# Asking for the second output block at unit 7, ahead of both loads of new values

## The chip, the cores and the metric

The kernel runs on one Trainium2 chip, the same program on all 8 NeuronCores. Each core has its own four sequences of the batch and its own copy of the instructions; no core waits for another, but they read the weights and caches from shared memory. The metric is the device time of the slowest core in microseconds (us). Before the change it is 205.49 us, the median of 3 runs (205.22 to 206.51).

## The reference, cut to what matters

Four residual layers on x of shape (32 sequences, 32 tokens, 512): two low-rank adapters, an expert layer, and attention with a paged cache. Nearly all of the time is in the attention:

```python
q = rope(rmsnorm(x @ Wq.T))        # 32 heads of 128
k = rope(rmsnorm(x @ Wk.T))        # 8 key heads of 128
v = x @ Wv.T
kc = k_cache[block_table]           # 512 cached keys per sequence and key head
vc = v_cache[block_table]
scores = q . concat(kc, k) * SCALE  # masked to the sequence's length
o = softmax(scores) . concat(vc, v)
x = x + o @ Wo.T                    # Wo: 512 x 4096
```

All is float32. Matrix products whose rounding matters are made of three products of a high and a low part (float32r), so keys, queries and the output weights are each split into `hi` and `lo`.

## The kernel before

**Units.** One core has 4 sequences and 8 key heads, so 32 units; unit s is sequence s // 8 and key head s % 8, with 128 query rows (32 tokens by 4 heads) and 544 keys (512 cached, 32 new). TensorE's loop over s (line 1006) runs scores(s), turns the probabilities of unit s - 2, makes values(s - 3), the product with the cached and new values, and turns the keys of unit s + 2. values(n) adds 1 to the semaphore `pv_done`, which so counts the units whose values are used up.

**Weights.** The attention's weights come in 20 blocks of 1 MB: 2 for keys, 2 for values, 8 for queries (blocks 0 to 11, the projections before the units), and 8 for the output (blocks 12 to 19, used after the units). They live in a ring of four buffers `w_in` and four `w_more`. "The first output block" is block 12, "the second" block 13.

**SyncE (SP)** issues all block loads in order (line 295). Its instructions come strictly one after another, so a wait holds up what stands behind it. For the first four output blocks it waits on `pv_done` (line 301). Between them it issues the loads of new values (line 287): the 32 rows of new values of a sequence are copied from `v_tok` into the free part of the value buffer that this sequence will use. There are two such buffers, so the load for sequence b (b = 2 or 3) has to wait until sequence b - 2 is used up: `pv_done` of 8 and of 16. The order before is: block 12 (4 units done), new values of sequence 2 (8), block 13 (9), new values of sequence 3 (16), block 14 (21), block 15 (23).

**GpSimd (POOL)** goes through a loop over s of its own (line 389). In it: it issues the gathers of cached keys (sequence 2 at s = 6, sequence 3 at s = 15) and values (sequence 2 at s = 12, sequence 3 at s = 20), each 2 MB; it copies the 32 new keys of unit s into the buffers that scores(s) reads (`place_new_keys`, lines 360 and 361, TensorE waits for it on `kn_placed`); and for s = 13 to 20 it first makes one of eight high parts of the output weights (`split_high_ahead`, line 352). Splits 0 to 3 read block 12, splits 4 to 7 read block 13. Split 4 is at s = 17, and it waits for block 13 to have landed. Each split also waits until the probabilities of unit s - 4 are normalised. The new keys of unit 17 are placed behind split 4.

**VectorE (DVE)** per unit: low part of the keys (line 757), the row minimum of the masked scores (line 721), normalisation (lines 731 and 733), low part of the output (line 739). Once in each sequence's turn it builds a mask (line 710); the last one is at s = 15 of its loop. **ScalarE (ACT)** per unit: high part of the keys, exponentials, copies out of PSUM.

Of the kernel before, what the change touches and what calls it, by code (L numbers as in the profile page):

```python
# [26 lines left out]
HQ, HK = 32, 8  # L27
# [8 lines left out]
NPRO = KB + VB + QB  # L36
# [3 lines left out]
SPLIT_FROM = HK * (B - 1)  # L40
# [37 lines left out]
def build(nc, a, out):  # L78
    with ExitStack() as ctx:
# [3 lines left out]
        def sem(name):  # L83
            return ctx.enter_context(nc.semaphore(name))
# [32 lines left out]
        def place(name, shape, dt=F32):  # L117
# [90 lines left out]
        pt_copied, pv_done, o_hi_done, o_lo_done = (  # L208
            sem("pt_copied"), sem("pv_done"), sem("o_hi_done"), sem("o_lo_done"))
# [23 lines left out]
        def block_home(m):  # L233

            return w_more[:, m - WRING] if WRING <= m < 2 * WRING else w_in[:, m % WRING]

        def block_ready(m):

            if WRING <= m < 2 * WRING:
                return more_ready[m - WRING], 16  # L240
            return w_ready[m % WRING], 16 * max(m // WRING, 1)
# [8 lines left out]
        def w_low_ready(eng, c):  # L250
            if on_pool[c]:
                eng.wait_ge(w_lo_pool, sum(on_pool[:c + 1]))
            else:
                eng.wait_ge(w_lo_dve, c + 1 - sum(on_pool[:c + 1]))
# [18 lines left out]
        @block.sync  # L273
        def _(sp):
            sp.dma_start(ids[:], a["ids"]).then_inc(ids_in, 16)
            sp.dma_start(x_t[:], a["x_t"]).then_inc(x_in, 16)
            sp.dma_start(w0b[:], a["l0_b"]).then_inc(w0b_in, 16)
            sp.dma_start(w0a[:], a["l0_a"]).then_inc(w0a_in, 16)

            sp.dma_start(w2b[0:R2], a["l2_b"]).then_inc(w2b_in, 16)  # L280
            sp.dma_start(w2a[:], a["l2_a"]).then_inc(w2a_in, 16)
            sp.dma_start(norm_w[:], a["norms"]).then_inc(norm_in, 16)

            sp.wait_ge(exp_in[0], 16 * B)
            sp.dma_start(w2[:], a["l2_w"]).then_inc(w2_in, 16)

            def load_new_values(b):
                sp.wait_ge(v_copied, VB)
                sp.wait_ge(v_padded, b % 2 + 1)
                if b >= 2:  # L290

                    sp.wait_ge(pv_done, HK * (b - 1))
                sp.dma_start(v_buf[b % 2][0:S, VCH], v_tok[S * b:S * (b + 1)]).then_inc(vn_in[b], 16)

            for m in range(NPRO + OB):
                if m == WRING:

                    sp.wait_ge(l1_done, 1)
                elif NPRO <= m < NPRO + WRING:

                    sp.wait_ge(pv_done, (HK // 2, HK + 1, SPLIT_FROM - 3, SPLIT_FROM - 1)[m - NPRO])
                old = m - (WRING if m >= NPRO else 2 * WRING)
                if 0 <= old < NPRO:

                    sp.wait_ge(proj_done, old + 1)
                elif old >= NPRO:

                    for c in range(KC * (old - NPRO + 1) - 2, KC * (old - NPRO + 1)):
                        w_low_ready(sp, c)
                sp.dma_start(block_home(m), a["l3_w"][m]).then_inc(block_ready(m)[0], 16)  # L310
                if m == NPRO - 1:
                    load_new_values(0)
                    load_new_values(1)
                if m in (NPRO, NPRO + 1):
                    load_new_values(m - NPRO + 2)

            for h in range(2):
                cols = slice(DM // 2 * h, DM // 2 * (h + 1))
                sp.wait_ge(y_copied, h + 1)
                sp.dma_start(out[:, cols], out_sb[:, cols]).then_inc(out_stored, 16)  # L320
            sp.wait_ge(out_stored, 32)
# [774 lines left out]
```

## Time and profile before

| | |
|---|---|
| median of 3 runs | 205.49 us (205.22 to 206.51) |
| the profiled execution's own time | 206.18 us |
| its span, slowest core (core 0) | 204.4 us |
| spans of the 8 cores | 204.4, 202.5, 201.8, 203.7, 203.2, 203.0, 201.5, 203.2 us |
| granted TensorE clock, mean of each core | 0.997 to 1.000 |
| TensorE matmul busy, core 0 | 183.3 us, 90% of the span |
| moved by DMA, core 0 | 45.41 MB, mean 222 GB/s |

The span runs from the first to the last instruction of a core; the execution's time is 1.78 us more than the longest span. Busy times overlap between engines. A timeline row gives start, duration, engine, line and operation, and in brackets how long the engine had been idle and what ended that.

### The profile page before, as it was taken

What the parts mean: (1) busy time and instruction counts of PE and PEld (TensorE: products, weight loads), DVE (VectorE), ACT (ScalarE), POOL (GpSimd) and SP (SyncE); (2) the same over time, 40 slices, a digit from 0 to 9 for tenths busy, and PEclk for the clock granted to TensorE, in tenths of its full rate; (3) what the DMA queues carried; (4) which work ended last, traced back from release to release, by engine and by line L of the source; (5) the groups of instructions that cost most, each with busy time, mean ns of one, the idle gap of its engine ahead of it and who ended that gap; (6) DMA issues with size and microseconds to landing.
All of it is one profiled execution on the core that took longest, in us unless ns stands there. A gap on an engine that the chain in (4) does not pass through costs nothing.

```text
span 204.4 us, 3469 instructions; the slowest of 8 cores (201.5 to 204.4 us)
## 1 busy us (share of the span) xinstructions
PE 183.3 (90%) x1156; PEld 150.2 (73%) x1156; DVE 126.4 (62%) x342; ACT 115.3 (56%) x307; POOL 59.7 (29%) x119
## 2 busy tenths in 40 slices
PE   4521989999999999899999999899999999999994
PEld 3510258444434556798899999899999999999993
DVE  1060033390599899779786778858767777247770
ACT  2006010352566657875786777677787776557761
POOL 4760010021022275351201532541365450002220
PEclk9999999999999999999999999999999999999998
DMA  6999799999999719969793399806514826004601
GB/s 100 308 307 349 220 324 322 332 334 354 348 330 350 258 48 301 282 242 327 239 266 156 109 293 314 332 20 204 221 27 184 319 95 205 3 0 167 244 0 51
DMA packets 6768, 45.41 MB, mean 222 GB/s; under 512 B 960, under 2 KB 1472, under 8 KB 2912
## 3 DMA queue, kind: packets, MB, share of 16 engines
q1 hardware_dynamic: 4416, 24.13, 36.1%
q0 software_dynamic: 2192, 20.97, 31.1%
q8 instruction: 9, 0.15, 0.3%
q10 hardware_dynamic: 144, 0.10, 0.2%
q14 instruction: 7, 0.06, 0.1%
HBM read 44.41 MB, written 0.26 MB: 219 GB/s over the span
## 4 chain that ended last, share of the span: by engine, by line
PE 58%; DVE 6%; issue 3%; ACT 2%; ACTq 0%; DVEq 0%
PE ps L818 44%; PE ps L959 7%; PE ps L931 6%; DVE sm L721 2%; DVE qo_lo L745 1%; PE ps L912 1%; DVE k_lo L757 1%; DVE r_out L699 1%; ACT pr L494 1%; ACT k_hi L485 0%; ACT qo_hi L476 0%; DVE stat L680 0%; DVE r_cos L669 0%; DVE stat L685 0%; ACT r_out L567 0%
## 5 line engine op out<-in xcount | busy, mean ns | idle before, releaser
L818 PE MATMUL ps<-pt,v_buf 128*128 128x128 f32 x320 | 41.0, 276 | 0.0
L818 PEld LDWEIGHTS ps<-pt,v_buf 128*128 128x128 f32 x320 | 38.2, 192 | 0.2 <-issue 0.2
L757 DVE TENSOR_TENSOR k_lo<-ps,k_hi 128x512 fp32r<-128x512 f32 x32 | 22.1, 690 | 18.3 <-ACT k_hi L485 18.3
L818 PE MATMUL ps<-w_in,x_t 128*128 128x512 f32 x64 | 28.8, 593 | 0.0
L503 ACT COPY pt<-ps 128x640 f32<-128x640 f32 x32 | 22.2, 693 | 11.5 <-PE ps L959 11.3
L263 POOL TENSOR_TENSOR w_lo<-w_in,w_hi 128x512 fp32r<-128x512 f32 x11 | 14.5, 1322 | 38.8 <-ACT w_hi L520 27.7
L494 ACT ACTIVATE pr<-sm,sm_min 128x544 f32<-128x544 f32 x32 | 24.1, 753 | 1.9 <-DVE sm_min L721 1.7
L452 ACT ACTIVATE sq_out<-ps 128x128 f32<-128x128 f32 x40 | 11.1, 277 | 23.6 <-PE ps L818 22.7
L818 PE MATMUL ps<-k_hi,qo_hi 128*128 128x288 f32 x64 | 21.4, 335 | 2.9 <-DVE sm_min L721 1.1
L721 DVE CUSTOM_DVE_ANT_0 sm<-ps,mask 128x544 f32<-128x544 f32 x32 | 22.9, 717 | 1.3 <-PE ps L818 0.8
L959 PE MATMUL ps<-consts_sb,pr 128*128 128x128 f32 x160 | 22.7, 273 | 0.0
L818 PEld LDWEIGHTS ps<-w_in,x_t 128*128 128x128 f32 x64 | 11.6, 191 | 11.9 <-issue 11.9
L931 PE MATMUL ps<-consts_sb,k_buf 128*128 128x128 f32 x128 | 19.1, 273 | 0.0
L485 ACT CAST k_hi<-ps 128x512 fp32r<-128x512 f32 x32 | 18.4, 575 | 0.7 <-PE ps L931 0.7
L818 PE MATMUL ps<-k_hi,qo_lo 128*128 128x288 f32 x64 | 18.4, 288 | 0.0
L818 PE MATMUL ps<-k_lo,qo_hi 128*128 128x288 f32 x64 | 18.4, 287 | 0.0
L959 PEld LDWEIGHTS ps<-consts_sb,pr 128*128 128x128 f32 x160 | 18.2, 140 | 0.2
L733 DVE TENSOR_SCALAR pr<-pr,row_inv 128x544 f32<-128x544 f32 x32 | 16.3, 509 | 1.1
L509 ACT CAST qo_hi<-ps 128x128 fp32r<-128x128 f32 x32 | 8.5, 265 | 14.2 <-PE ps L818 14.1
L931 PEld LDWEIGHTS ps<-consts_sb,k_buf 128*128 128x128 f32 x128 | 15.0, 141 | 1.1 <-issue 1.1
L263 DVE TENSOR_TENSOR w_lo<-w_in,w_hi 128x512 fp32r<-128x512 f32 x21 | 13.3, 693 | 3.6 <-ACT w_hi L520 3.6
L818 PEld LDWEIGHTS ps<-k_hi,qo_hi 128*128 128x128 f32 x64 | 12.1, 189 | 4.7 <-issue 3.1
(102 smaller groups left out, 321.8 us busy)
## 6 DMA issues: line engine op xcount, KB each, us to landing
w_in<-in_l_w SPq DMA_DIRECT2D x16, 1024.0 KB, 12.3
w_more<-in_l_w SPq DMA_DIRECT2D x4, 1024.0 KB, 21.2
w<-in_l_w SPq DMA_DIRECT2D x1, 1024.0 KB, 7.4
v_buf<-v_tok SPq DMA_DIRECT2D x4, 128.0 KB, 12.5
w2a<-in_l_a SPq DMA_DIRECT2D x1, 320.0 KB, 6.1
x_t<-in_x_t SPq DMA_DIRECT2D x1, 256.0 KB, 3.1
w0b<-in_l_b SPq DMA_DIRECT2D x1, 256.0 KB, 5.0
w0a<-in_l_a SPq DMA_DIRECT2D x1, 256.0 KB, 5.4
```

What stands on the lines that cost most here:

```text
L263: ops.tensor_tensor(w_lo[:, q % 2, chunk(part)], w_in[:, (NPRO + q) % WRING, chunk(part)], w_hi[:, q % 2, chunk(part)].bitcast(F32), ALU.s ...
L452: nc.scalar.activation(sq_out[:], ps[:, PROJ[m], tile(h)], ACT.Square, accum_out=stat[:, n % 2, SQ, h:h + 1]).then_inc(sq_done, 1)
L485: nc.scalar.copy(k_hi[:, s % 2, 0:L], ps[:, KT_BANK[s]]).then_inc(k_hi_done, 1)
L494: nc.scalar.activation(pr[:, s % 2, 0:KEYS], sm[:, s % 2], ACT.Exp, bias=sm_min[:, s % 2:s % 2 + 1], scale=-1.0, accum_out=row_sum[:, s % ...
L503: nc.scalar.copy(pt[:, s % 2], ps[:, PT_A:PT_B + 1].rearrange("p b n -> p (b n)")[:, 0:KPAD]).then_inc(pt_copied, 1)
L509: nc.scalar.copy(unit(qo_hi, s), ps[:, O_BANK, 0:P]).then_inc(o_hi_done, 1)
L721: nc.vector.tensor_tensor_reduce(out=sm[:, p], in0=ps[:, 0:2].rearrange("p b n -> p (b n)")[:, SC:SC + KEYS], in1=mask[:, b % 2], scale=-S ...
L733: nc.vector.tensor_scalar(pr[:, p, 0:KEYS], pr[:, p, 0:KEYS], row_inv[:, p:p + 1], None, ALU.mult).then_inc(p_normed, 1)
L757: nc.vector.tensor_tensor(k_lo[:, s % 2, 0:L], ps[:, KT_BANK[s]], k_hi[:, s % 2, 0:L].bitcast(F32), ALU.subtract).then_inc(k_lo_done, 1)
L818: return nc.tensor.matmul(o, lhsT, rhs, start=start, stop=stop)
L931: ins = nc.tensor.transpose(ps[:, KT_BANK[s], tile(c)], k_buf[b][:, c, tile(k)], ident)
L959: ins = nc.tensor.transpose(o, pr[:, s % 2, tile(c)], ident)
```

## The change

Block 13 is asked for when 7 units are used up in place of 9, and ahead of the load of new values of sequence 2. The loads of new values of sequences 2 and 3 keep their own waits (8 and 16 units) and now both stand behind block 13. The order after is: block 12 (4), block 13 (7), new values of sequence 2 (8), new values of sequence 3 (16), block 14 (21), block 15 (23). No other engine's instructions change.

```diff
@@ the loop over blocks on SyncE @@
                 elif NPRO <= m < NPRO + WRING:
 
-                    sp.wait_ge(pv_done, (HK // 2, HK + 1, SPLIT_FROM - 3, SPLIT_FROM - 1)[m - NPRO])
+                    sp.wait_ge(pv_done, (HK // 2, HK - 1, SPLIT_FROM - 3, SPLIT_FROM - 1)[m - NPRO])
...
                 if m == NPRO - 1:
                     load_new_values(0)
                     load_new_values(1)
-                if m in (NPRO, NPRO + 1):
-                    load_new_values(m - NPRO + 2)
+                if m == NPRO + 1:
+                    load_new_values(2)
+                    load_new_values(3)
```

## Rows read from the trace of the kernel before

**Rows 1.** The page's head, and the spans of the cores.

```profile
span 204.4 us, 3469 instructions; the slowest of 8 cores (201.5 to 204.4 us)
core 0: 204.4 us, clock 0.997
core 2: 201.8 us, clock 1.000
core 3: 203.7 us, clock 1.000
core 7: 203.2 us, clock 0.997
```

**Rows 2.** Chain of waits, core 0: start, duration (us), what.

```profile
108.76 1.12 PE ps L818 x10
...
130.28 0.66 issue
```

**Rows 3.** Timeline, SyncE's DMA issues, core 0: start, duration, engine, line, what.

```profile
99.99 0.33 SPq L310 DMA_DIRECT2D w_in<-in_l_w  x1
112.81 0.51 SPq L293 DMA_DIRECT2D v_buf<-v_tok  x1
115.61 0.33 SPq L310 DMA_DIRECT2D w_in<-in_l_w  x1
136.53 0.51 SPq L293 DMA_DIRECT2D v_buf<-v_tok  x1
```

**Rows 4.** The same on core 2.

```profile
111.10 0.51 SPq L293 DMA_DIRECT2D v_buf<-v_tok  x1
133.92 0.51 SPq L293 DMA_DIRECT2D v_buf<-v_tok  x1
```

**Rows 5.** The same on core 3.

```profile
112.73 0.51 SPq L293 DMA_DIRECT2D v_buf<-v_tok  x1
135.83 0.51 SPq L293 DMA_DIRECT2D v_buf<-v_tok  x1
```

**Rows 6.** Timeline, GpSimd, core 0.

```profile
114.20 0.63 POOL L352 CAST w_hi<-w_in 128x512 fp32r<-128x512 f32 x1
...
123.65 0.21 POOL L361 CAST k_lo<-kn_lo 128x32 fp32r<-128x32 f32 x1
129.71 0.61 POOL L352 CAST w_hi<-w_in 128x512 fp32r<-128x512 f32 x1 [5.84 <-DMA w_in<-in_l_w]
```

**Rows 7.** Timeline, GpSimd, core 2.

```profile
123.18 0.61 POOL L352 CAST w_hi<-w_in 128x512 fp32r<-128x512 f32 x1 [1.02 <-DVE pr L733]
...
125.98 0.62 POOL L352 CAST w_hi<-w_in 128x512 fp32r<-128x512 f32 x1 [1.88 <-DVE pr L733]
```

**Rows 8.** Timeline, VectorE, core 2.

```profile
125.41 0.50 DVE L733 TENSOR_SCALAR pr<-pr,row_inv 128x544 f32<-128x544 f32 x1
...
126.03 0.84 DVE L710 TENSOR_SCALAR mask<-positions,len_b 128x512 f32<-128x512 int32 x1
```

**Rows 9.** Timeline, VectorE, core 3.

```profile
127.05 0.76 DVE L733 TENSOR_SCALAR pr<-pr,row_inv 128x544 f32<-128x544 f32 x1
...
127.93 0.93 DVE L710 TENSOR_SCALAR mask<-positions,len_b 128x512 f32<-128x512 int32 x1
```

**Rows 10.** Line 710 on core 0: duration in ns, least, median, most.

```profile
L710 DVE TENSOR_SCALAR mask<-positions,len_b x4: 475/477/478, 55.3 to 127.7; 128x512 f32<-128x512 int32 x4
```

**Rows 11.** Stretches, core 0: busy us (instructions) by engine, clock, DMA share, GB/s.

```profile
108.00:111.00 3.00, 3.00 (x28) 3.00 (x27) 1.95 (x6) 1.78 (x5) 0.36 (x2) 1.00 0.44 172
111.00:114.00 3.00, 3.00 (x29) 3.00 (x28) 2.11 (x6) 2.33 (x6) 1.36 (x3) 1.00 0.03 5
...
117.00:120.00 3.00, 3.00 (x28) 3.00 (x27) 2.13 (x7) 2.27 (x6) 1.05 (x5) 1.00 1.02 344
```

**Rows 12.** DMA issues of core 0 from 110 to 120 us: KB, us to landing.

```profile
w_in<-in_l_w SPq DMA_DIRECT2D x1, 1024.0 KB, 14.0
v_buf<-v_tok SPq DMA_DIRECT2D x1, 128.0 KB, 2.3
v_buf<-in_v_rows,kv_idx POOLq DMA_INDIRECT x1, 13.2
```

**Rows 13.** The page's DMA issues: median us to landing; and line 293's.

```profile
w_more<-in_l_w SPq DMA_DIRECT2D x4, 1024.0 KB, 21.2
w<-in_l_w SPq DMA_DIRECT2D x1, 1024.0 KB, 7.4
...
DMA to landing us min/median/max: 2.3/12.5/23.2
```

**Rows 14.** DMA issues of core 0 from 95 to 110 us.

```profile
w_in<-in_l_w SPq DMA_DIRECT2D x1, 1024.0 KB, 11.6
```

## The prediction

> **What bounds the kernel now.** I read the spans first: core 0 is the slowest with 204.4 us, core 3 follows with 203.7, core 7 with 203.2 [rows 1]. The execution took 206.18 us, so 1.78 us lie around the span. Then the chain of waits of core 0: from 100.6 to 168 us it is TensorE without a break, unit after unit, with one piece in between that is no work, 0.66 us of "issue" at 130.28 [rows 2]. To size what the break costs I take the time between the two loads of new values on SyncE, which are released by 8 and by 16 finished units. Core 0 needs 136.53 - 112.81 = 23.72 us for these 8 units [rows 3], core 2 only 133.92 - 111.10 = 22.82, or 2.85 a unit [rows 4], core 3 23.10 [rows 5]. So core 0 loses 0.90 us there, core 3 0.28 and core 2 nothing.
>
> What holds core 0 up is seen on GpSimd: after placing the new keys of unit 16 (done at 123.86) it stands idle for 5.84 us until block 13 has landed at 129.71 [rows 6]. The new keys of unit 17 stand behind that split, and scores(17) waits for them. The stall of 5.84 costs 0.90, so GpSimd has a cover of about 4.9 us: a landing by 129.71 - 0.90 = 128.8 would have cost nothing. Block 13 was issued at 115.61 [rows 3] and took 14.0 us, beside a gather of 2 MB that took 13.2 [rows 12]; the DMA engines were full (share 1.02 from 117 to 120), after a hole with a share of 0.03 from 111 to 114 [rows 11].
>
> **The change, part by part.** *Block 13's issue moves up.* The eighth unit is finished at 112.8, where the load of new values is issued [rows 3]. The products of the unit before it run from 108.76 for 1.12 us, so 7 units are finished at 109.88 [rows 2] and SyncE issues at about 109.95. That is 5.65 us ahead of 115.61. The instruction itself takes 0.33 us of a queue that is otherwise idle [rows 3]: nothing on the path.
>
> *When it lands.* No row shows a block loaded from that moment. Low end: the 3 us of 111 to 114 are empty, and 1 MB at the 344 GB/s of [rows 11] takes 3.1 us, so 113 or a little later. High end: its own 14.0 us beside the gather [rows 12] gives 124.0. The nearest row is the other single block that met little traffic, 7.4 us [rows 13]: 117.4, which I take. All three are ahead of 128.8, and ahead of the moment at which GpSimd could start split 4 anyway: on core 2, where the block was in time, that was when VectorE had normalised the probabilities, at 123.18 [rows 7], 12.08 us after its 8th unit; on core 0 that is 112.81 + 12.08 = 124.9. So the wait for the DMA goes on every core, the wait for VectorE of some 1 us takes its place, and 0.90 us go from core 0.
>
> *New values of sequence 2.* They keep their release at 8 units (112.81), but stand in SyncE's queue of transfers behind block 13 where before they were alone and landed in 2.3 us [rows 12]. Bounds: 2.3, or the longest landing of such a load, 23.2 [rows 13]. values(16) wants them only after 16 units, at 112.81 + 22.82 = 135.6, and 112.81 + 23.2 = 136.0; values(16) begins about 1.7 us (a unit of 2.85 less the 1.12 of one values) behind the 16th, at 137.3. Covered at both ends: 0. *New values of sequence 3* wait for 16 units before and after, with nothing queued in front of them in either order; block 14 waits for 21 units and stands behind them as before: 0.
>
> *The gather of values of sequence 2* is issued at 113.0 and is wanted at 137.3. Before it had 11 us of block 13 beside it, now at most the rest of block 13; at worst it waits for the whole of it, 4.4 us more than its 13.2, landing at 130.6. 0. The keys of sequence 3, asked for at 122.0, get the DMA engines to themselves: 0 or better.
>
> *GpSimd beside VectorE.* With split 4 in time, split 5 falls on the last mask. On core 2 the split at 125.98 lies over the mask, which took 0.84 us [rows 7, 8]; on core 0, where GpSimd stood idle then, it took 0.478 [rows 10]. So core 0 takes on 0.36 us on VectorE. Core 3 shows the cover: there two operations were stretched, 0.76 against 0.50 and 0.93 against 0.48 [rows 8 to 10], 0.71 in all, and TensorE lost 0.28 [rows 5]; so about 0.43 are hidden, and 0.36 lie within: core 2 lost nothing. I take 0, bounds 0 and 0.28. The Trainium skill, on the page "SBUF — State Buffer", section "Who interferes with whom", speaks against the change here: VectorE in a two-port mode and GpSimd exclude each other for a whole instruction, so the mask would be blocked for up to a whole split. The trace agrees that the mask is longer beside a split, 0.84 for 0.48.
>
> **The sum.** Core 0: 204.4 - 0.90 = 203.5. Core 3, which had its own stretched pair because block 13 came just then, loses 0.28 of its 203.7 and comes to 203.4; core 7 stays at 203.2. So core 0 is still the slowest, and the execution goes from 206.18 to 205.28, 0.4% less. The median of the runs stands 0.69 below the profiled execution. If what sets them apart is this stall, the median holds only 0.2 of it and goes to 205.3; if the median held the whole 0.90, it goes to 204.6. The first fits better, as the lowest run, 205.22, is about the profiled time without the stall. I forecast 205.1.
>
> **The rivals.** *Hidden anyway.* On five of the eight cores the two loads of new values stand 22.8 to 22.9 us apart, so the landing cost them nothing or nearly (core 2 is the row shown), and the stall sets the time only where the slowest core has it. If in most executions it hasn't, the time stays at 205.5. For it: two of three runs lie at 205.2 and 205.5. Against: in the execution that the profile shows, the two slowest cores, 0 and 3, both had it.
>
> *The port takes back part.* The collision of split and mask costs core 0 what it cost core 3, since the split may start a little earlier or later against VectorE. It decides when more than 0.43 us is added on VectorE. The price by core 3's rows is 0.28: 206.18 - 0.90 + 0.28 = 205.56, on the median between 204.9 and 205.6. Against: core 2 runs exactly the order that core 0 will have. By the page's rule, read at its full length, the mask would wait for a whole split of 0.61 us, 0.18 over the cover.
>
> *Slower: block 12 comes late.* Cores run up to 2 us apart, and a leading core now asks for block 13 at 108.2 (core 2: 111.10 less a unit of 2.85) while core 0's block 12, issued at 99.99 with 11.6 us to landing [rows 3, 14], has 3.4 us to go. The split of block 12 on core 0 starts at 114.20 [rows 6], 2.6 us after that landing, and the cover of 4.9 stands behind it. It decides from 7.5 us of extra delay. At the 21.2 us of a block loaded in a crowd [rows 13] it would land at 121.2, 7.0 us late for GpSimd, 2.1 past the cover: 206.18 - 0.90 + 2.1 = 207.4, and 206.7 to 207.6 seen from the median (205.49 with 0.2 or nothing taken off, plus 1.2 to 2.1). Against: core 0's DMA share from 108 to 111 is 0.44 [rows 11], so most of block 12 is through by then.
>
> *A larger gain.* The 206.51 run may hold a stall of more than core 0's 0.90; if such executions are the rule where it is timed, the change takes 2 us or more off them, to 203.4. Nothing in the three runs speaks for it.
>
> **How the numbers follow.** 1% of 205.49 is 2.05 us, about what a measurement of this kernel can tell from no change; the stall is 0.90, so the forecast is itself "no change by 1%". Chances: forecast 0.62 (own range 204.4 to 205.6), hidden anyway 0.17, port 0.10, block 12 late 0.06 (two thirds of it over 1%), larger gain 0.05 (four fifths over 1%). So faster by over 1% 0.04, slower 0.04, within 0.92. The range goes down to 204.6 less the lower spread of the runs (205.49 - 205.22 = 0.27) and 0.1, so 204.2, and up to 206.4, just under the highest run of before, for a median of which the port or late runs take part; it leaves out the two outer cases and what a rare slow median adds.
>
> **What would show it.** On every core the block-13 issue about 2.85 us ahead of the load of new values and not 2.80 behind it; a landing before 120; split 4 released by VectorE and not by a DMA; no 0.66 us of "issue" at unit 17 on the chain; 22.8 us between the two loads of new values on cores 0, 3 and 4 too; the last mask at 0.84 on all cores. It is wrong if split 0 waits for block 12, if that distance stays above 23, or if a new piece of "issue" appears in the chain.

## The result, and the profile after

The changed kernel takes 205.27 us (median of 34 runs) against 205.91 us for the kernel before (median of 34), a ratio of 0.9963 with a 95% interval of 0.9951 to 0.9975: 0.4% less. Some runs fall into a slower state of the chip (229.73 us before and 231.92 after, and in experiments 1 to 4 some at 225.8 to 232.1), and the ratios are of the other runs alone. A repetition, experiments 10 and 11, gave 0.9985 (0.9968 to 1.0002), so the size is known only as something between nothing and half a per cent; the mechanism is known much better, from the traces.

The profiled execution took 205.17 us, its span is 203.4 us, and the slowest core is core 4. Behind the change all lines from 316 on are one higher: line 818 of before is 819 here, and so on. The page's head:

```profile
span 203.4 us, 3469 instructions; the slowest of 8 cores (201.9 to 203.4 us)
```

Core 4's chain of waits from 101 to 150 us, as shares by line; nothing but TensorE is in it:

```profile
by line: PE ps L819 66.2%; PE ps L960 18.9%; PE ps L932 15.2%
```

SyncE's issues on core 4 (line 310 a block, line 293 new values; x2 in the first row joins blocks 12 and 13, and the second row is block 13 by itself):

```profile
99.83 10.26 SPq L310 DMA_DIRECT2D w_in<-in_l_w  x2
109.75 0.33 SPq L310 DMA_DIRECT2D w_in<-in_l_w  x1
112.67 0.51 SPq L293 DMA_DIRECT2D v_buf<-v_tok  x1
135.49 0.51 SPq L293 DMA_DIRECT2D v_buf<-v_tok  x1
149.70 0.33 SPq L310 DMA_DIRECT2D w_in<-in_l_w  x1
```

GpSimd on core 4 from its last new keys to the second block's splits:

```profile
123.50 0.21 POOL L362 CAST k_lo<-kn_lo 128x32 fp32r<-128x32 f32 x1
124.69 0.62 POOL L353 CAST w_hi<-w_in 128x512 fp32r<-128x512 f32 x1 [0.98 <-DVE pr L734]
127.55 0.61 POOL L353 CAST w_hi<-w_in 128x512 fp32r<-128x512 f32 x1 [1.94 <-DVE pr L734]
```

Block 13 is issued at 109.75, 2.92 ahead of the load of new values, where core 0 before issued it 2.80 behind [rows 3]. Split 4, at 124.69, has waited 0.98 us for VectorE; the 5.84 us for the DMA [rows 6] are gone, and with them the 0.66 of "issue" in the chain [rows 2]. The other 0.24 of core 0's 0.90 lay in scores(17) right behind that piece, six operations that took 1.00 there and take 0.75 in a unit that did not wait:

```profile
127.43 0.75 PE ps L818 x6
130.94 1.00 PE ps L818 x6
```

The two loads of new values stand 22.82 us apart, as on core 2 before [rows 4].

VectorE on core 4, the last normalisation before the mask and the mask:

```profile
126.98 0.50 DVE L734 TENSOR_SCALAR pr<-pr,row_inv 128x544 f32<-128x544 f32 x1
...
127.60 0.84 DVE L711 TENSOR_SCALAR mask<-positions,len_b 128x512 f32<-128x512 int32 x1
```

The DMA issues of core 0 from 108 to 120 us (KB, then us from issue to landing):

```profile
w_in<-in_l_w SPq DMA_DIRECT2D x1, 1024.0 KB, 6.5
v_buf<-v_tok SPq DMA_DIRECT2D x1, 128.0 KB, 3.9
v_buf<-in_v_rows,kv_idx POOLq DMA_INDIRECT x1, 11.1
```

The mask is stretched to 0.84, as on core 2 before [rows 8], and so it is on all eight cores. Block 13 lands in 6.5 us and not 14.0, the gather in 11.1 and not 13.2, the new values in 3.9 and not 2.3 [rows 12].

**A measure for the rest.** SyncE issues block 12 when 4 units are done and block 14 when 21 are. On every core of the changed kernel these two issues are 49.86 or 49.87 us apart (core 4: 149.70 - 99.83), and behind block 14 each core takes another 53.6 or 53.7. So a core's span is the moment at which it has done 4 units (the issue of block 12), plus 49.86, plus 53.7, plus what it loses on the way. The loss can be read to about 0.02 us from one profile, where a ratio of times needs many runs for 0.3%. Before, the eight cores lost 0.90, 0.02, 0, 0.27, 0.34, 0, 0 and 0.03.

### The profile page after: what moved, and what is told of

Same layout as the page of the kernel before. It is cut to its first block, busy times and chain, and to the rows that moved or that the text cites. A ratio compares the mean times of both kernels' runs of the same rounds, so it can differ in the third digit from the quotient of the medians.

```text
span 203.4 us, 3469 instructions; the slowest of 8 cores (201.9 to 203.4 us)
## 1 busy us (share of the span) xinstructions
PE 183.0 (90%) x1156; PEld 150.2 (74%) x1156; DVE 126.6 (62%) x342; ACT 115.3 (57%) x307; POOL 59.5 (29%) x119
## 4 chain that ended last, share of the span: by engine, by line
PE 58%; DVE 6%; issue 2%; ACT 2%; ACTq 0%; DVEq 0%
PE ps L819 44%; PE ps L960 7%; PE ps L932 6%; DVE sm L722 2%; DVE qo_lo L746 1%; PE ps L913 1%; DVE k_lo L758 1%; DVE r_out L700 1%; ACT pr L495 1%; ACT k_hi L486 0%; ACT qo_hi L477 0%; DVE stat L681 0%; DVE r_cos L670 0%; DVE stat L686 0%; ACT r_out L568 0%
## 5 line engine op out<-in xcount | busy, mean ns | idle before, releaser
L819 PE MATMUL ps<-w_in,x_t 128*128 128x512 f32 x64 | 28.8, 593 | 0.0
L453 ACT ACTIVATE sq_out<-ps 128x128 f32<-128x128 f32 x40 | 11.1, 277 | 23.6 <-PE ps L819 22.7
L521 ACT CAST w_hi<-w_in 128x512 fp32r<-128x512 f32 x24 | 13.1, 618 | 3.8 <-PE ps L819 3.8
## 6 DMA issues: line engine op xcount, KB each, us to landing
v_buf<-v_tok SPq DMA_DIRECT2D x4, 128.0 KB, 13.2
```

What stands on the lines that cost most here:

```text
L453: nc.scalar.activation(sq_out[:], ps[:, PROJ[m], tile(h)], ACT.Square, accum_out=stat[:, n % 2, SQ, h:h + 1]).then_inc(sq_done, 1)
L521: nc.scalar.copy(w_hi[:, q % 2, chunk(part)], w_in[:, m % WRING, chunk(part)]).then_inc(w_hi_done, 1)
L819: return nc.tensor.matmul(o, lhsT, rhs, start=start, stop=stop)
```

## The experiments

**1. The order alone, 9 units.** The edit to the changed kernel:

```diff
-  (HK // 2, HK - 1, SPLIT_FROM - 3, SPLIT_FROM - 1)
+  (HK // 2, HK + 1, SPLIT_FROM - 3, SPLIT_FROM - 1)
```

> The new order (block 13, then both loads of new values), but block 13 still asked for when 9 units are used up. Theory (the stall comes from the moment at which block 13 is asked for, through GpSimd): time as before, ratio 0.999 to 1.001; on the slowest core GpSimd still waits for the DMA at split 4, and the two loads of new values now stand 20.0 us apart (16 units less 9) plus the stall. Rival (the gain comes from moving the load of new values of sequence 2 out of block 13's way): ratio 0.996, as with the whole change. Rival (new values late): the load of sequence 2's new values, now issued at 115.6 behind a block of 14 us, would hold values(16) at 137; it would have to land after 137.3, 21.7 us after its issue, to cost anything.

Measured: ratio 0.9982 (0.9957 to 1.0006), which decides nothing. The trace does: GpSimd waits for the DMA at split 4 on all eight cores, and cores 7 and 5 lose 0.84 and 0.27. SyncE on core 7:

```profile
98.98 15.96 SPq L310 DMA_DIRECT2D w_in<-in_l_w  x2
149.68 0.33 SPq L310 DMA_DIRECT2D w_in<-in_l_w  x1
```

and GpSimd there, at split 4:

```profile
128.64 0.61 POOL L353 CAST w_hi<-w_in 128x512 fp32r<-128x512 f32 x1 [5.77 <-DMA w_in<-in_l_w]
```

149.68 - 98.98 = 50.70, 0.84 too many. The order of the loads alone does not take the stall away. The new values of sequence 2, now up to 15.8 us on their way, cost nothing: six cores, with 9.6 to 14.4 us, lost nothing, and the two with 15.7 and 15.8 lost what their late block explains (the table below).

**2. Eleven units.** The same place, `HK + 3`.

> The new order, but block 13 asked for when 11 units are used up, 5.7 us later than before. Theory: it is issued at about 121.3 and lands 9 to 14 us later, 130.3 to 135.3, against the 128.8 that GpSimd's cover allows: 1.5 to 6.5 us of stall on each core where before it was 0 to 0.9; time 0.6 to 5.6 us over that of before, ratio 1.003 to 1.027, growing one for one with the landing past the limit. Rival (the landing of block 13 is hidden anyway, the difference between the two kernels being something else): ratio 0.998 to 1.002.

Measured: ratio 0.9969 (0.9944 to 0.9995). The theory's number fell: asked for 5.7 us later than before, the block cost no more than before. Losses 0.77 on core 1, 0.31 on core 6, none on the others. Core 0's DMA issues from 115 to 125 us, block 13 among them:

```profile
w_in<-in_l_w SPq DMA_DIRECT2D x1, 1024.0 KB, 6.1
```

Core 1, split 4 on GpSimd, and then what stands in its chain of waits:

```profile
128.99 0.61 POOL L353 CAST w_hi<-w_in 128x512 fp32r<-128x512 f32 x1 [5.68 <-DMA w_in<-in_l_w]
```

```profile
129.72 0.54 issue
```

Issued at 120.45 on core 0 it landed in 6.1 us, over all cores in 6.1 to 8.1, against 8.8 to 14.0 from 115.6. The gather of values had then been under way for 8.3 us, not 2.6; the gather of cached keys, also 2 MB, began only 0.7 us behind the block. So the moment of asking sets the landing only together with what else is under way. The limit on the landing itself held: core 1 had it 29.56 us behind block 12's issue and lost 0.77.

**3. Five units.** The same place, `HK // 2 + 1`.

> The new order, block 13 asked for when 5 units are used up, at about 103.4, right behind block 12. Theory: once the block is ahead of 124.9 on the slowest core nothing more is to be had, ratio 0.996 as with the whole change, the 8 units in 22.8 us on all cores. Rival (block 12 comes late because block 13 and the gather of keys go beside it): split 0 waits for a DMA, and beyond a landing of 119 the time grows; ratio over 0.998, up to 1.01 if block 12 takes 21 us.

Measured: no core waits for a DMA at any split, all eight are at 49.86 or 49.87; ratio 0.9955 (0.9925 to 0.9984). Asking earlier than the change does is no worse and no better. The rival that block 12 would come late is refuted for this distance: its split on core 7 starts at 113.79, directly behind the gather's issue, with no wait.

**4. The kernel before, new keys first.** GpSimd places the new keys ahead of the split; SyncE untouched.

```diff
                 if HK + 5 <= s < HK + 5 + AHEAD:
+                    place_new_keys(s)
                     pool.wait_ge(p_normed, s - 3)
                     split_high_ahead(s - HK - 5)
...
-                place_new_keys(s)
+                if not HK + 5 <= s < HK + 5 + AHEAD:
+                    place_new_keys(s)
```

> The kernel before, with nothing changed on SyncE; only GpSimd places the new keys of unit s ahead of the split of that s (s = 13 to 20) in place of behind it. Theory (the late block hurts only through the new keys that stand behind split 4): the wait for the DMA of up to 5.8 us on GpSimd stays, but the cover grows by one unit, from 4.9 to 7.7 us, so TensorE loses nothing: ratio 0.996, the same gain as the change by another way. Rival (the gain of the change is from less traffic of the DMA engines beside the units, or from the mask and the split on VectorE): ratio 1.000.

Measured: ratio 0.9970 (0.9939 to 1.0001), which holds both the 0.996 of the theory and the 1.000 of the rival; in the trace seven cores are at 49.84 to 49.87 and core 7 at 50.03. No landing there was later than 29.2 us behind block 12's issue, so this run alone hardly tries the longer cover; experiments 6 and 7 do. The 0.17 on core 7 cannot come through the new keys, which were placed ahead of the split. They come from VectorE beside GpSimd's splits: the normalisation took 0.94 for 0.50, and TensorE's turning of the probabilities that it feeds took 0.71 for 0.55:

```profile
129.76 0.94 DVE L735 TENSOR_SCALAR pr<-pr,row_inv 128x544 f32<-128x544 f32 x1
129.79 0.61 POOL L352 CAST w_hi<-w_in 128x512 fp32r<-128x512 f32 x1
```

```profile
130.80 0.71 PE ps L961 x5
```

So a late block has a second, smaller way to TensorE: split 5 follows split 4 at once and falls on a normalisation.

**5. The kernel before, the gather of values two units later.**

```diff
-                elif s == HK + 4:
+                elif s == HK + 6:
                     pool.wait_ge(pv_done, HK)
                     gather_values(2)
```

> The kernel before, with the gather of values of sequence 2 issued by GpSimd two units later (s = 14 for 12, at about 120 us in place of 113). Theory (block 13 took up to 14 us because it shared the DMA engines with this gather): issued at 115.6 as before, block 13 now has some 4.5 us to itself and lands within 9 us on all cores; GpSimd's wait for the DMA at split 4 is under 1 us, no stall, 49.86 us between the issues of block 12 and 14 on all cores. Rival (a block of 1 MB takes 9 to 14 us there for another reason, such as the memory shared with the other cores): landings and waits as before, up to 14 and 5.8 us. The gathered values must land within 17 us to be in time.

Measured: block 13, issued at its old moment, landed in 4.8 to 6.3 us on all eight cores; GpSimd never waited for it, and all are at 49.85 to 49.87. (The gather came 1.7 us behind the block's issue, at 117.3 on core 0, and not at the 120 expected. This kernel was timed once, so only its trace speaks, as in experiments 8 and 9.) Core 0:

```profile
w_in<-in_l_w SPq DMA_DIRECT2D x1, 1024.0 KB, 5.3
```

Against 14.0 [rows 12], with only the gather's place changed: the 14 us were the gather already under way. Both loads together are what filled the DMA engines behind the hole of [rows 11]; the change puts the block into the hole, this edit puts the gather behind the block, and either removes the stall.

**6 and 7. Thirteen units, without and with the new keys first.** Place `HK + 5`, and in the second the edit of experiment 4.

> The new order, block 13 asked for when 13 units are used up, 17.1 us after the changed kernel asks. The run with 11 units did not lose what was expected, because the block, asked for when the gather of values was nearly through, landed after some 6 us and not 9 to 14. Theory (only the landing counts, against a limit of 28.8 us behind the issue of block 12, as worked out before the change): issued 27.05 us behind block 12, landing no sooner than 6 us later beside the gather of keys, so 33 or more, every core loses 4.3 to 7 us between the issues of block 12 and block 14 (49.86 us without a stall), and the time is 210 to 213. Rival (GpSimd's wait for block 13 does not reach TensorE except by chance): a loss under 1 us on all cores, 205 to 206.

> As the run with 13 units, and GpSimd places the new keys of unit s ahead of the split of that s. Theory (TensorE waits because the new keys of unit 17 stand behind split 4): now the keys of unit 18 are the first behind it, so the cover is one unit, 2.85 us, longer on every core, and the loss is 2.85 us less than in the run with 13 units: 1.5 to 4.2 us, time 207 to 210. Rival (TensorE waits for something else that the late block holds up, the splits themselves or VectorE): the loss is the same in both runs.

Measured: 215.35 us, ratio 1.0429 (1.0350 to 1.0509), and 213.21 us, 1.0316 (1.0256 to 1.0376). The losses on the eight cores are 7.9 to 9.4 us (mean 8.67), and 2.4 to 6.6 (mean 5.27), at landings that are alike: on the mean 35.63 and 35.76 us behind block 12's issue. So letting the new keys of unit 17 go first takes 3.40 us off in these profiles (the medians of the times are 2.1 apart). That is the unit of 2.85 and 0.55 more, or 0.7 with the 0.13 between the landings; the rival without a difference falls. Both losses are over what was expected, and the granted clock shows why. The chain of core 3 without the edit:

```profile
130.69 3.62 issue
134.31 1.70 PE ps L819 x6
136.01 1.07 PE ps L960 x5
```

Its timeline of TensorE, and its stretches (behind the length: PE, PEld, DVE, ACT, POOL busy, granted clock, DMA share, GB/s):

```profile
134.31 0.58 PE L819 MATMUL ps<-k_hi,qo_hi 128*128 128x288 f32 x1 [5.43 <-issue]
```

```profile
130.00:134.00 4.00, 0.00 (x0) 0.00 (x0) 0.67 (x1) 0.00 (x0) 0.71 (x3) 0.78 0.55 174
134.00:138.00 4.00, 3.69 (x17) 3.73 (x18) 1.31 (x4) 0.69 (x1) 2.44 (x9) 0.50 0.00 0
138.00:142.00 4.00, 4.00 (x32) 4.00 (x32) 1.55 (x5) 2.17 (x5) 0.53 (x3) 0.87 0.02 4
```

The same three views of core 2 with the edit, where the wait was shorter:

```profile
134.30 0.39 issue
134.69 0.99 PE ps L821 x6
135.68 0.55 PE ps L962 x5
```

```profile
134.69 0.37 PE L821 MATMUL ps<-k_hi,qo_hi 128*128 128x288 f32 x1 [2.20 <-DVE k_lo L760]
```

```profile
134.00:138.00 4.00, 3.31 (x28) 3.34 (x29) 1.90 (x6) 1.32 (x3) 3.25 (x11) 1.00 0.02 4
```

```profile
134.74 0.37 PE L821 MATMUL ps<-k_hi,qo_hi 128*128 128x288 f32 x1 [2.74 <-DVE k_lo L760]
134.00:135.50 1.50, 0.76 (x6) 0.79 (x7) 0.00 (x0) 0.00 (x0) 1.50 (x7) 1.00 0.00 0
136.00:138.00 2.00, 2.00 (x11) 2.00 (x11) 1.18 (x4) 0.69 (x1) 0.92 (x4) 0.50 0.00 0
```

Its landing was 3.2 past its limit and it lost 4.61, 1.4 more. So the excess is there in both runs, on the mean 1.8 us without the edit and 1.2 with it, and the difference between the two is where the 0.7 above comes from.

**8 and 9. The changed kernel, the last mask elsewhere.** At s = 21, then at s = 19 of VectorE's loop (`2 * HK + 3` in the second):

```diff
-                if s % HK == HK - 1 and s // HK + 2 < B:
-                    start_sequence(s // HK + 2)
+                if s in (HK - 1, 2 * HK + 5):
+                    start_sequence(2 if s < HK else 3)
```

> The changed kernel, with the last mask built at s = 21 of VectorE's loop in place of s = 15, where GpSimd makes no split. It measures the 0.36 us that split 5 adds to the mask. Theory (VectorE's cover of 0.43 us hides it): the mask takes 0.48 in place of 0.84 on all cores, and the 49.86 us between the issues of block 12 and block 14 stay to within 0.02. Rival (the collision costs TensorE something in the changed kernel): they fall below 49.80.

Measured: neither the theory's 0.48 nor a mask by itself. The mask fell on GpSimd's first low part; VectorE and GpSimd on core 0:

```profile
145.09 1.58 DVE L711 TENSOR_SCALAR mask<-positions,len_b 128x512 f32<-128x512 int32 x1
145.11 1.28 POOL L263 TENSOR_TENSOR w_lo<-w_in,w_hi 128x512 fp32r<-128x512 f32 x1 [2.00 <-PE ps L932]
```

and its chain of waits:

```profile
145.96 0.64 issue
```

It took 1.58 in place of 0.48, and all eight cores were at 50.52 to 50.55, 0.68 too many. 1.10 more on VectorE cost 0.68, so the cover in front of the mask is 0.42.

> The changed kernel with the last mask at s = 19 of VectorE's loop. At s = 21 it fell on GpSimd's first low part (1.28 us), took 1.58 us and cost 0.68 on every core, so 1.10 more on VectorE left 0.42 uncovered less than itself: a cover of about 0.42. At s = 19 GpSimd should have nothing under way. Theory (a cover of 0.42 hides the 0.36 that the mask has in the changed kernel): the mask takes 0.48 and the 49.86 us stay to within 0.02. Rival (the 0.36 costs something): they fall below 49.80.

Measured: line 711 on core 0,

```profile
L711 DVE TENSOR_SCALAR mask<-positions,len_b x4: 476/476/478, 54.7 to 138.6; 128x512 f32<-128x512 int32 x4
```

and 49.86 or 49.87 on all eight cores, as with the mask at 0.84. The 0.36 that the change puts on VectorE costs nothing.

**10 and 11. Both kernels once more, on one chip.**

> The kernel before once more, as a control: its ratio to itself should hold 1, and shows how far ratios such as 0.997 and 0.998 of the other runs can be told from it. In its trace the theory expects that every core whose block 13 lands later than 28.8 us behind the issue of block 12 loses the difference between the issues of block 12 and 14 (49.86 us without a stall), and no other core loses more than 0.35. Rival: losses that do not follow the landing.

> The changed kernel once more, on the same chip as the control. Theory: 49.86 us between the issues of block 12 and block 14 on all eight cores again, ratio about 0.996 of the kernel before. Rival (that all eight cores had no stall was chance): some core shows a loss, or a landing that GpSimd waits for.

Measured: 0.9996 (0.9968 to 1.0024) for the kernel before against itself, 0.9985 (0.9968 to 1.0002) for the changed one. In the traces the changed kernel is again at 49.85 to 49.87 on all cores; before, cores 5, 3 and 7 lost 1.22, 1.02 and 0.16. SyncE, GpSimd and the chain of core 5 before:

```profile
99.42 0.33 SPq L310 DMA_DIRECT2D w_in<-in_l_w  x1
150.50 0.33 SPq L310 DMA_DIRECT2D w_in<-in_l_w  x1
```

```profile
129.47 0.61 POOL L352 CAST w_hi<-w_in 128x512 fp32r<-128x512 f32 x1 [6.17 <-DMA w_in<-in_l_w]
```

```profile
129.72 0.98 issue
```

Four profiles that kept the split ahead of the new keys and asked for block 13 at 9 or 11 units (the kernel before twice, and experiments 1 and 2) give 32 cores. In order of the landing's distance to block 12's issue (a landing being the start of the split that waited for it), the nine from 29.0 on:

| landing behind block 12's issue, us | 29.02 | 29.15 | 29.30 | 29.35 | 29.56 | 29.66 | 29.72 | 29.85 | 30.05 |
|---|---|---|---|---|---|---|---|---|---|
| lost, us | 0.03 | 0.16 | 0.27 | 0.31 | 0.77 | 0.84 | 0.90 | 1.02 | 1.22 |

The losses do not grow one for one throughout, and the rows say why. The five from 29.56 on all give a limit of 28.8 (landing less loss: 28.79 to 28.83). On the next two, 29.30 and 29.35, it is 29.0: there the copy of the high part of the new keys (line 361, 360 in the kernel before) took 0.21, on the five 0.41 to 0.45, with VectorE's normalisation already under way beside it. On the first two the chain has no "issue" at all. Their normalisation took 0.81 and 0.92 for 0.50, and the core of experiment 4 with a landing at 29.17 and the new keys out of the way lost 0.17 as well; so these two are no evidence for the path through the keys. They show a cover in front of the normalisation: 0.31, 0.42 and, in experiment 4, 0.44 more cost 0.03, 0.16 and 0.17, so it is about 0.27.

Of the 23 cores with an earlier landing, 21 lost 0.02 or less. The other two are cores 3 and 4 of the first profile, with 0.27 and 0.34 at landings of 26.98 and 27.05: there two splits in a row fell on VectorE's normalisation and mask [rows 9]. Core 2 of the repeated profile landed between them, at 27.00, and in it one of the two is missing. Its rows, VectorE and then split 5:

```profile
126.80 0.75 DVE L733 TENSOR_SCALAR pr<-pr,row_inv 128x544 f32<-128x544 f32 x1
127.67 0.47 DVE L710 TENSOR_SCALAR mask<-positions,len_b 128x512 f32<-128x512 int32 x1
127.72 0.90 POOL L352 CAST w_hi<-w_in 128x512 fp32r<-128x512 f32 x1
```

The normalisation was stretched as on core 3, but the mask was not (here the split was, to 0.90), and the core lost 0.02. So it takes both, as far as one core can show it.

## Why the prediction was right, and where it was off

- *The bound and the stall.* Right: the stall went with GpSimd's wait for block 13. Experiments 1, 6 and 7 show the path, through the new keys behind the split; experiment 5 shows the cause of the late landing.
- *The cover of 4.9 us, a landing by 128.8.* It came from one core. Five cores of the table give 28.79 to 28.83 us behind block 12's issue for the 28.8 forecast; two, with the new keys' copy not stretched, give one 0.2 later. The rest of the table does not bear on it.
- *The issue.* Forecast 109.95 on a core like core 0, and 2.85 ahead of the load of new values; measured 2.92.
- *The landing.* Forecast 7.4 us, measured 5.2 to 6.9 where the trace gives it for block 13 alone. The term was sized a little high, and nothing hung on it.
- *New values behind the block.* Forecast up to 23.2 and covered; measured 2.5 to 5.6 in the changed kernel, and still covered at 15.8 in experiment 1.
- *VectorE beside GpSimd.* Forecast 0.84 for the mask and a cover of 0.43, so nothing; measured 0.84, 0.42 and nothing. The Trainium skill's rule on the page "SBUF — State Buffer", by which a mask would be blocked for a whole instruction, fits the 1.58 of experiment 8 (0.48 and 1.10 beside an instruction of 1.28) better than the 0.84, where the mask was held for 0.36 beside one of 0.62. At its full length it would have put the mask some 0.2 over the cover; the 0.36 measured stays under it.
- *The sum on the profiled execution.* 0.90 off the slowest core. The three profiles with block 13 at 9 units show what this is on others: taking each core's loss away, the longest span falls by 0.90, 0.27 (204.1 to 203.8) and 1.0 (204.2 to 203.2), 0.7 on the mean. The medians moved by 0.64 in the first comparison and by 0.3 in the repetition (205.77 to 205.44).
- *The median.* Here a step was off. The forecast of 205.1 went by a median of 205.49 from three runs and gave it 0.2 us of the stall. With 34 runs the median before is 205.91, so the three were low by 0.4, and the median moved by 0.64, more of the stall than the 0.2 that the sum allowed. The time came out 0.17 above the forecast, and the gain 0.64 in place of 0.4. That the time was so near is in part luck: the base was too low and the gain too small, and the two errors offset each other. How much of the stall the median holds is not settled, as the repetition shows less.
- *The rivals.* "Hidden anyway" is refuted by the losses on 8 of the 24 cores that ask at 9 units, and in each of the three profiles the slowest core had one. "The port takes back part" and "block 12 comes late" did not happen, the latter not even at 5 units. (The low end of the latter's range, by its own terms, is 205.49 - 0.2 + 1.2 = 206.5 and not 206.7.) No larger gain appeared.
- *My expectation for 11 units* was wrong, and it corrects the argument: I took the landing as issue plus a fixed time. It is issue plus a time that ran from 5 to 14 us with what was already under way: a gather begun shortly before the block made it long, one begun shortly behind it did not.

## What to carry to other kernels

A wait on one engine reaches the critical engine through what stands behind it in that engine's order, so its price is the landing less a limit, zero until the limit and about one for one past it, as long as TensorE's clock holds: find the limit from the one core that lost time, and check it on the others, where collisions of other engines can move it by some tenths. When a transfer is late, look first at what shares the DMA engines with it; moving either of two loads into a hole before them is worth more than asking earlier as such. Two fixed events on a quiet queue, such as two issues on SyncE, measure a stall to hundredths of a microsecond where the time of the whole kernel can't.

## What the runs showed of the hardware

- A load of 1 MB, issued 2.6 us behind the issue of a gather of 2 MB on GpSimd's queue, took 8.4 to 14.3 us from issue to landing (the kernel before twice, experiments 1 and 4). Issued 8.3 us behind it, it took 6.1 to 8.1 (experiment 2); issued 1.7 us ahead of it, 4.8 to 6.3 (experiment 5); and 3.1 us ahead, 4.8 to 7.4 (the changed kernel twice, experiments 8 and 9).
- TensorE idle for 5.4 us came back at half its clock and lost about 2.0 us more; idle for 2.7 us it came back at full clock, fell to half about 1 us later while busy and lost about 1.4 more; idle for 2.2 us it kept its full clock (experiments 6 and 7).
- A mask on VectorE from int32 positions took 0.48 us alone, 0.84 beside a GpSimd cast of 0.62, and 1.58 beside a GpSimd subtraction of 1.28.
- The spread of the cores, 201 to 204 us, is nearly all in the moment at which they have done 4 units, 97.4 to 101.1 us over all the profiles here; from there each core repeats itself to 0.02 us but for the stall. What sets that moment was not tried.
